# A two-layer decoder on one core: cross-attention queries projected a step sooner, maxima turned in another bank

## Chip, cores and metric

One core of a Trainium2 chip runs the whole program. The metric is the device time of one execution in microseconds. Its engines run side by side, each through its own list of instructions, and meet at semaphores: TensorE (PE, matrix products and transposes), VectorE (DVE), ScalarE (ACT), GpSimd (POOL) and SyncE (SP, which here issues DMA transfers).

## What is computed

Two decoder layers over 16 sequences of 100 rows of width 256, all in float32. Each layer is mixer, cross-attention and mixture of experts, each with a residual and a LayerNorm. The part that matters here is the cross-attention, with 16 heads of 16 and 361 context rows per sequence (layer 1 also has an integer mask over the keys):

```
q = split(x @ wq + bq); k = split(ctx @ wk + bk); v = split(ctx @ wv + bv)
scores = einsum('bhqd,bhkd->bhqk', q, k) / sqrt(16)        # layer 1: where(mask == 0, -inf, scores)
out    = softmax(scores) @ v                               # heads merged
x      = layernorm(x + out @ wo + bo)
```

After it every row of x gets router logits (8 experts in layer 0, 16 in layer 1), of which two are taken.

## The kernel before

The stages follow one another. `cross_attention` (L585) is one function, called twice: as stage `xa0` (layer 0, about 272 to 600 us) and `xa1` (layer 1, with mask, about 1075 to 1430 us). It works on one sequence per "body". Every engine has its own function `body(at)`, and `pipeline` (L103) runs it for i = -3, -2, ... with i as the sequence in hand: bodies up to 3 are written out, 4 to 11 run as two turns of a hardware loop of four bodies each, and 12 and later are written out again. `at.on(k)` says whether sequence i+k exists. So one body does different steps for different sequences.

Matrix products with keys, values and queries are made exact enough by splitting numbers into a high and a low fp32r part ("split"). The order on TensorE is written by hand: a body has eight steps p = 0 to 7 (one per pair of heads), and in each come, in this order,
- `row_scores` (L851) of sequence i+1, queries on partitions, from which VectorE takes the maximum per row and head (`row_max`, L1085, in xa1 L1093);
- `column_scores` (L868 mask, L870) of sequence i, keys on partitions, in units u = 0 to 11 shared out by `UNITS`: 0 and 1 in step 0, 2 in step 1, 3 and 4 in step 2, 5 in step 3, 6 and 7 in step 4. ScalarE takes their exponential (L1027). Sixteen extra rows of the queries hold minus the maximum, so that it is subtracted in the product;
- `outputs` of sequence i-1: PV in step 2 (L969, 96 small products into bank `ps_o`), transposes in 4 and 6 (L975, L980), the output projection with `wo` in 7 (L985), all in `ps_o`;
- `project`, all in bank `ps_p`: keys K0 and K1 of sequence i+3 in steps 0 and 1 (L892), `max_transpose(1, i)` in step 2 (L877), values of i+1 in 3 and 4 (L912), expert ranks and `max_transpose(0, i+1)` in 5 (L925, L926), transpose of x in 6 (L936, L940), query projection of i+3 and router logits in 7 (L949, L954).

How the maxima reach the scores: for heads 0 to 7 (h = 0) and 8 to 15 (h = 1), GpSimd splits them (`split_max`, L759 and L761, tile `xa_nz`), TensorE turns them (`max_transpose`), ScalarE copies them to `xa_nzT` (`take_max`, L1015), and GpSimd multiplies them out over the heads into the extra rows of `xa_qs` (`spread_max`, L772, 16x800). `column_scores` of units 0 and 6 wait for the two spreads.

How a query reaches the scores: `project` step 7, VectorE adds the bias (L1219), GpSimd splits (L793, L795), SP stores to DRAM (L707), and six loads (L718) bring it back packed as `xa_qs`; `row_scores` wait for these. Keys go the same way: ScalarE (L1032), GpSimd `split_keys` (L781, L783), SP (L701), and loads on ScalarE's queue (L1009).

GpSimd's own order in body i: `split_max(1, i)`; query split; `split_keys(0)`; `rstd` (L801); `split_keys(1)`; `spread_max(1, i)`; `xb` (L811); `split_max(0, i+1)`; `spread_max(0, i+1)`; low part of the context (L820); and, for an earlier sequence, two scatters by indirect DMA (L831) that send rows to their expert slots. They wait for `r_slot`, which VectorE works out (L1184, L1186) just behind y, the sum of output projection and residual (L1121). The next body's `split_max(1)` stands behind the scatters.

At the start of a stage VectorE also splits the weights (L1069, L1071) and clears the value tiles (L1073, L1076).

Of the kernel before, what the change touches and what calls it, by code (L numbers as in the profile page):

```python
# [22 lines left out]
F32 = mybir.dt.float32  # L23
# [8 lines left out]
P = 128  # L32
SEQS = 16
ROWS = 100
D = 256
# [549 lines left out]
def cross_attention(nc, dram, name, early, x_in, x_out, kd, qd, routes, xs, mask=None):  # L585
# [15 lines left out]
    x, ctx = early.x, early.ctx  # L601
# [44 lines left out]
    if mask is not None:  # L646
# [14 lines left out]
        "w_hi", "w_lo", "wq", "cr_hi", "cr_lo", "set", "va_set", "qs_set", "ones", "xT_ps", "xT_sb", "q_ps", "q_sb", "q_hi", "q_lo", "xb", "mb", "mbT",  # L661
# [5 lines left out]
    x_landed, c_landed = early.x_landed, early.c_landed  # L667
# [24 lines left out]
    with st.block() as block:  # L692
        @block.sync
        def _(sp):
# [8 lines left out]
            def body(at):  # L703
                i = at.i
                if at.on(2):
                    need(sp, s["q_lo"], i + 3)
                    sp.dma_start(qd_rows[i + 2], qp[at.slot(2, 2)][:, :, :, :].rearrange("p h c n -> p (h c) n").bitcast(F32)).then_inc(q_stored[at.slot(2, 2)], 16)  # L707
                if at.on(3):
                    store_k(0, at)
                if at.on(2):  # L710
# [8 lines left out]
                if at.on(3):  # L719
                    store_k(1, at)  # L720
# [3 lines left out]
                if at.on(4) and not (isinstance(i, int) and i < -2):  # L724
                    need(sp, s["xT_ps"], i + 3)
                    need(sp, s["xb"], i + 3)
                    sp.dma_start(x[at.slot(4, 2)][:, :], x_in[i + 4]).then_inc(x_landed[at.slot(4, 2)], 16)
# [14 lines left out]
        def _(pool):  # L742
# [9 lines left out]
            pool.wait_ge(s["set"], 5 if mask is not None else 4)  # L752

# [9 lines left out]
            def spread_max(h, j, k):  # L763

                need(pool, nzT_sb[h], j + 1)
                if h == 0:
                    need(pool, nz_sb[0], j + 1)
                else:
                    need(pool, k_lo[1], cap(j + 4))
                    need(pool, s["rstd"], j - 1)  # L770
# [14 lines left out]
            def body(at):  # L785
# [3 lines left out]
                if at.on(2):  # L789
                    need(pool, s["q_sb"], i + 3)  # L790
                    if at.on(0):
                        need(pool, q_stored[at.slot(2, 2)], earlier(at, 2, 1, 2))
                    pool.tensor_tensor(qp[at.slot(2, 2)][:, 0, :, :], q[:, :, :], zero[:, :].unsqueeze(2).to_broadcast([P, KC, ROWS]), ALU.add).then_inc(s["q_hi"], 1)  # L793
                    need(pool, s["q_hi"], i + 3)
                    pool.tensor_tensor(qp[at.slot(2, 2)][:, 1, :, :], q[:, :, :], qp[at.slot(2, 2)][:, 0, :, :], ALU.subtract).then_inc(s["q_lo"], 1)  # L795
                if at.on(3):
                    split_keys(0, at)
# [4 lines left out]
                if at.on(3):  # L802
                    split_keys(1, at)
                if at.on(0):
                    if at.on(-4):
                        need(pool, sent[at.slot(-4)], whole(at, -4, 2, 4))
                    spread_max(1, i, at.slot(0))
                if at.on(2):
                    need(pool, x_landed[at.slot(2, 2)], at.landed(2, 2))
                    need(pool, s["y_sb"], i - 1)  # L810
                    pool.tensor_tensor(xb[at.slot(2)][:, :], x[at.slot(2, 2)][:, :], bo[0:ROWS, :], ALU.add).then_inc(s["xb"], 1)  # L811
# [13 lines left out]
                if isinstance(i, int) and i == -4:  # L825
                    pool.tensor_scalar(wq[:, :, :], wq[:, :, :], HD ** -0.5, None, ALU.mult).then_inc(s["wq"], 1)
                    pool.tensor_scalar(bq[:, :], bq[:, :], HD ** -0.5, None, ALU.mult).then_inc(s["wq"], 1)
# [11 lines left out]
        def _(pe):  # L839
# [34 lines left out]
            def max_transpose(h, j):  # L874

                need(pe, nz_sb[h], j + 1)
                pe.transpose(ps_p[0:ONES, 0:ROWS], nz[h][:, :], ident[0:ROWS, 0:ROWS]).then_inc(nz_ps[h], 1)  # L877

            def project(p, at):
                i = at.i  # L880
                if p < 2 and at.on(3):
                    if p == 0:
                        need(pe, s["cr_lo"], i + 4)
                        need(pe, s["q_sb"], i + 3)
# [10 lines left out]
                if p == 2 and at.on(0):  # L895
                    need(pe, k_ev[1], cap(i + 4))
                    need(pe, s["lg"], i - 2)
                    need(pe, nzT_sb[0], i + 1)
# [1442 lines left out]
```

## Time and profile before

| | |
|---|---|
| time, median of 3 runs | 1685.17 us (1683.85 to 1689.04) |
| time of the profiled execution | 1692.39 us |
| its span, first to last instruction | 1690.3 us |
| TensorE busy | 1343.7 us (79%) |
| VectorE busy | 997.2 us (59%) |
| GpSimd busy | 853.7 us (51%) |
| ScalarE busy | 612.7 us (36%) |
| mean granted clock of TensorE | 0.895 |

The shares are means over stages with different limits. A granted clock of 1.00 stands for 2.4 GHz, 0.5 for 1.2 GHz; the 0.895 is the mean of stretches at either. In a timeline row, the bracket at the end tells how long the engine was idle before that instruction and what released it; "issue" is time in which it waited for nothing that the profile shows.

### The profile page before, as it was taken

To read this page: it belongs to the slowest core of one execution; us is meant where nothing else is said; L and a number is where in the kernel's file an instruction comes from. 1 tells how busy PE (TensorE), PEld (TensorE's weight loads), DVE (VectorE), ACT (ScalarE), POOL (GpSimd) and SP (SyncE) were. 2 spreads that over 40 slices of the span, in tenths; PEclk is the share of its full clock that TensorE was granted. 3 is DMA by queue.
4 is the path that set the end of the run, shared out by engine and by line. 5 is a ranking of instruction groups with operands and counts; after the bars stand their busy time and mean duration, and the time that the engine had idled before them with its cause. 6 is when DMAs were issued, how large, how long until landed. Compare 5 with 4: busy or idle time off the path is not lost. (4 is left out here: it accounts for less than half of the span.)

```text
span 1690.3 us, 37864 instructions
## 1 busy us (share of the span) xinstructions
PE 1343.7 (79%) x11474; PEld 1149.1 (68%) x11475; DVE 997.2 (59%) x3183; ACT 612.7 (36%) x1398; POOL 853.7 (51%) x874
## 2 busy tenths in 40 slices
PE   7989984799999727999999789579989994079930
PEld 6878883688888626878788578469878893056620
DVE  3656553577788545333343378467888883365536
ACT  2333331354454421222222279334544442134310
POOL 3443334667777325576860065566776753122246
PEclk9999995899999858999999989689999997589975
DMA  5566666766665263222200042376666641712223
GB/s 153 105 129 132 121 128 153 184 175 180 181 178 149 49 238 141 102 99 99 99 28 28 23 121 66 87 200 177 183 186 161 168 119 46 300 52 79 79 78 106
DMA packets 147618, 214.73 MB, mean 127 GB/s; under 512 B 36304, under 2 KB 134178, under 8 KB 145698
## 3 DMA queue, kind: packets, MB, share of 16 engines
q1 hardware_dynamic: 129078, 142.42, 31.3%
q10 hardware_dynamic: 9216, 35.60, 8.4%
q0 software_dynamic: 9200, 35.17, 6.0%
q8 instruction: 65, 1.06, 0.3%
q14 instruction: 59, 0.48, 0.1%
HBM read 130.71 MB, written 82.38 MB: 126 GB/s over the span
## 5 line engine op out<-in xcount | busy, mean ns | idle before, releaser
L1027 ACT ACTIVATE xa_pT<-xa_ps_t 121x400 f32<-121x400 f32 (+1 forms) x384 | 180.7, 504 | 194.8 <-PE xa_ps_t L870 188.2
L870 PE MATMUL xa_ps_t<-xa_qs,xa_ks 112*121 112x200 f32 (+1 forms) x768 | 157.7, 311 | 13.0 <-POOL xa_qs L772 10.9
L851 PE MATMUL xa_ps_s<-xa_ks,xa_qs 96*100 96x362 f32 x512 | 137.8, 352 | 22.9 <-DMA xa_qs<-qd 14.2
L772 POOL TENSOR_TENSOR xa_qs<-xa_nzT,xa_w_pick 16x800 fp32r<-16x800 f32 x64 | 98.2, 1534 | 100.7 <-ACT xa_nzT L1015 60.9
L870 PEld LDWEIGHTS xa_ps_t<-xa_qs,xa_ks 112*121 112x121 f32 (+1 forms) x768 | 129.3, 190 | 25.2 <-issue 8.1
L1093 DVE CUSTOM_DVE_ANT_0 xa_junk<-xa_ps_s,xa_mb 100x361 bf16<-100x361 f32 x256 | 125.4, 529 | 25.1 <-issue 25.0
L1085 DVE TENSOR_REDUCE xa_nmx<-xa_ps_s 100x2 f32<-100x722 f32 x128 | 115.0, 905 | 37.8 <-PE xa_ps_s L851 36.7
L1429 POOL TENSOR_TENSOR w_split<-w_raw,w_zero 128x6144 fp32r<-128x6144 f32 x7 | 73.0, 10423 | 94.0 <-DVEq L1681 85.5
L1658 DVE TENSOR_TENSOR ff_h<-ff_ps_u,ff_rg 128x512 f32<-128x512 f32 x64 | 44.3, 692 | 121.3 <-PE ff_ps_u L1576 77.8
L1606 PE MATMUL ff_ps_y<-w_split,ff_hT_hi 128*128 x256 | 99.1, 420 | 15.0 <-DVE ff_hT_lo L1662 13.2
L2043 POOL TENSOR_TENSOR ff_rstd<-ff_ve,ff_minus_half 128x1 f32<-128x1 f32 x40 | 30.3, 759 | 146.2 <-DVE ff_ve L2145 146.2
L831 POOL DMA_INDIRECT xs<-xa_xo,r_slot x64 | 65.7, 1027 | 71.1 <-DVE r_slot L1186 61.4
L1431 POOL TENSOR_TENSOR w_split<-w_raw,w_split 128x6144 fp32r<-128x6144 f32 x7 | 94.0, 13429 | 0.6
L1631 ACT ACTIVATE ff_hT_hi<-ff_ps_h 128x512 fp32r<-128x512 f32 x64 | 38.3, 599 | 149.7 <-PE ff_ps_h L1585 149.7
L851 PEld LDWEIGHTS xa_ps_s<-xa_ks,xa_qs 96*100 96x100 f32 x512 | 74.3, 172 | 24.9 <-DMA xa_qs<-qd 14.9
L1576 PE MATMUL ff_ps_g<-w_split,ff_xT_hi 128*128 x256 | 85.1, 414 | 7.2 <-POOL w_split L1431 3.6
L1576 PE MATMUL ff_ps_u<-w_split,ff_xT_hi 128*128 x256 | 81.6, 400 | 0.0
L892 PE MATMUL xa_ps_p<-xa_cr_hi,xa_wkr_hi 128*128 128x362 f32 x128 | 53.4, 417 | 33.3 <-POOL xa_cr_lo L820 27.1
L1626 ACT ACTIVATE ff_rg<-ff_ps_g 128x512 f32<-128x512 f32 x64 | 38.3, 598 | 103.9 <-PE ff_ps_g L1576 103.9
L969 PE MATMUL xa_ps_o<-xa_pT,xa_va 121*32 121x100 f32 (+1 forms) x3072 | 73.0, 250 | 0.6 <-DVE xa_y L1121 0.6
L1607 PE MATMUL ff_ps_y<-w_split,ff_hT_lo 128*128 x256 | 72.4, 283 | 0.0
L317 POOL TENSOR_TENSOR sa_qm<-sa_qT,sa_hm 128x800 f32<-128x800 f32 x32 | 48.1, 1523 | 47.0 <-DVE sa_qT L531 47.0
(310 smaller groups left out, 3949.5 us busy)
## 6 DMA issues: line engine op xcount, KB each, us to landing
xa_ks<-kd ACTq DMA_DIRECT2D x192, 181.0 KB, 4.0
xs<-sa_zeros SPq DMA_DIRECT2D x16, 1664.0 KB, 10.7
kd<-xa_kp SPq DMA_DIRECT2D x64, 362.0 KB, 3.5
w_raw<-in_ff_w POOLq DMA_DIRECT2D x7, 3072.0 KB, 10.8
xa_ctx<-in_ctxT SPq DMA_DIRECT2D x32, 361.0 KB, 4.2
xa_qs<-qd SPq DMA_DIRECT2D x192, 50.0 KB, 2.2
ff_x<-xs SPq DMA_DIRECT2D x72, 128.0 KB, 2.0
xs<-ff_y SPq DMA_DIRECT2D x72, 128.0 KB, 1.7
```

Of the source, the lines that this page charges most:

```text
L772: pool.tensor_tensor(qs[k][rows, h, :, :, :].rearrange("p r g n -> p (r g) n"), nzT[h][rows, :].unsqueeze(1).to_broadcast([ONES, 8, ROWS]) ...
L851: done = pe.matmul(ps_s[0:ROWS, 2 * (p % 2) + r, 0:KEYS_EVEN], qs[at.slot(1)][0:PACK, p // 4, r, p % 4, :], ks[k][0:PACK, p, :], start=Tru ...
L870: done = pe.matmul(ps_t[0:kn, u % 2, g * 2 * ROWS:(g + 1) * 2 * ROWS], ks[k][0:PACK + ONES, 2 * t + g, k0:k0 + kn], qs[at.slot(0)][0:PACK ...
L969: done = pe.matmul(ps_o[g * VW:(g + 1) * VW, j * ROWS:(j + 1) * ROWS], va[prv][0:kn, k, h, :], pT[prv][0:kn, h, k, :], start=k == 0, stop= ...
L1027: act.activation(pT[at.slot(0, 2)][0:kn, 4 * t:4 * t + 4, c, :], ps_t[0:kn, u % 2, 0:QUAD].rearrange("p (h n) -> p h n", h=4), ACT.Exp).th ...
L1085: dve.tensor_reduce(nmx[k][:, 2 * p:2 * p + 2], ps_s[0:ROWS, 2 * (p % 2):2 * (p % 2) + 2, 0:KEYS], AX.X, ALU.max, negate=True).then_inc(s[ ...
L1093: done = dve.tensor_tensor_reduce(junk[:, 2 * (p % 2) + r, :], ps_s[0:ROWS, 2 * (p % 2) + r, 0:KEYS], mb[k][:, :], -1.0, -2.0 * MASKED, AL ...
L1429: pool.tensor_tensor(hi, raw, self.zero[:, :].to_broadcast([P, self.width]), ALU.add).then_inc(self.hi_done, 1)
L1431: pool.tensor_tensor(lo, raw, hi, ALU.subtract).then_inc(ready, 1)
L1576: done = pe.matmul(bank[:, :], xT[nx][par][:, c, :], gu[:, at, nw, m, c, k * HALF:(k + 1) * HALF], start=c == 0 and nx == nw, stop=c == KC ...
L1606: pe.matmul(ps_y[:, :].rearrange("p (n d) -> p n d", n=2), hT[0][:, q, :], down[:, at_post, :, q, :], start=q == 0, stop=False)
L1607: done = pe.matmul(ps_y[:, 0:D], hT[1][:, q, :], down[:, at_post, 0, q, :], start=False, stop=q == FC - 1)
```

## The change

- The x transpose and the query projection run for sequence i+4 in body i instead of i+3, so the pipelines of TensorE, VectorE and ScalarE begin one body earlier (`pipeline(..., 4, 3, 4, ...)`). x is kept in four buffers, and loaded for i+6. GpSimd splits the query of i+3 in body i, SP stores it, and the packed loads of sequence i+2 come first in SP's body. K0 of a sequence waits until the query of the sequence behind it is evicted (`q_sb` i+4).
- The factor 1/sqrt(16) is no longer multiplied into `wq` on GpSimd at the start; VectorE applies it as it evicts the query (`scalar_tensor_tensor`). The bias is scaled on GpSimd, earlier.
- `max_transpose(1, i)` moves from step 2 (behind PV, bank `ps_p`) to step 1, ahead of column unit 2, into bank `ps_o`; it also waits for `y_sb`. `take_max(1, i)` on ScalarE moves ahead of the eviction of K1. PV waits for `nzT_sb[1]`.
- `spread_max(1, i)` on GpSimd moves ahead of `split_keys(1)`.

The diff, without its unchanged lines but for a few and without the list of semaphore names:

```diff
...
-    x, ctx = early.x, early.ctx
+    x, ctx = early.x + [st.sb(f"x{k}", [ROWS, D]) for k in (2, 3)], early.ctx
...
-    x_landed, c_landed = early.x_landed, early.c_landed
+    x_landed, c_landed = early.x_landed + [st.sem(f"x_landed{k}") for k in (2, 3)], early.c_landed
...
-                    need(sp, s["q_lo"], i + 3)
-                    sp.dma_start(qd_rows[i + 2], qp[at.slot(2, 2)][:, :, :, :].rearrange("p h c n -> p (h c) n").bitcast(F32)).then_inc(q_stored[at.slot(2, 2)], 16)
-                if at.on(3):
-                    store_k(0, at)
-                if at.on(2):
...
+                    need(sp, s["q_lo"], i + 4)
+                    sp.dma_start(qd_rows[i + 3], qp[at.slot(3, 2)][:, :, :, :].rearrange("p h c n -> p (h c) n").bitcast(F32)).then_inc(q_stored[at.slot(3, 2)], 16)
+                    store_k(0, at)
...
-                if at.on(4) and not (isinstance(i, int) and i < -2):
+                if at.on(6):
...
-                    sp.dma_start(x[at.slot(4, 2)][:, :], x_in[i + 4]).then_inc(x_landed[at.slot(4, 2)], 16)
+                    sp.dma_start(x[at.slot(6)][:, :], x_in[i + 6]).then_inc(x_landed[at.slot(6)], 16)
...
+            pool.tensor_scalar(bq[:, :], bq[:, :], HD ** -0.5, None, ALU.mult).then_inc(s["bq"], 1)
...
-                    need(pool, k_lo[1], cap(j + 4))
+                    need(pool, s["q_lo"], cap(j + 4))
+                    need(pool, k_lo[0], cap(j + 4))
...
                     split_max(1, i, at.slot(0, 2))
-                if at.on(2):
-                    need(pool, s["q_sb"], i + 3)
-                    if at.on(0):
-                        need(pool, q_stored[at.slot(2, 2)], earlier(at, 2, 1, 2))
-                    pool.tensor_tensor(qp[at.slot(2, 2)][:, 0, :, :], q[:, :, :], zero[:, :].unsqueeze(2).to_broadcast([P, KC, ROWS]), ALU.add).then_inc(s["q_hi"], 1)
-                    need(pool, s["q_hi"], i + 3)
-                    pool.tensor_tensor(qp[at.slot(2, 2)][:, 1, :, :], q[:, :, :], qp[at.slot(2, 2)][:, 0, :, :], ALU.subtract).then_inc(s["q_lo"], 1)
...
+                    need(pool, s["q_sb"], i + 4)
+                    if at.on(1):
+                        need(pool, q_stored[at.slot(3, 2)], earlier(at, 3, 1, 2))
+                    pool.tensor_tensor(qp[at.slot(3, 2)][:, 0, :, :], q[:, :, :], zero[:, :].unsqueeze(2).to_broadcast([P, KC, ROWS]), ALU.add).then_inc(s["q_hi"], 1)
+                    need(pool, s["q_hi"], i + 4)
+                    pool.tensor_tensor(qp[at.slot(3, 2)][:, 1, :, :], q[:, :, :], qp[at.slot(3, 2)][:, 0, :, :], ALU.subtract).then_inc(s["q_lo"], 1)
                     split_keys(0, at)
...
-                if at.on(3):
-                    split_keys(1, at)
...
                     spread_max(1, i, at.slot(0))
+                if at.on(3):
+                    split_keys(1, at)
...
-                    need(pool, x_landed[at.slot(2, 2)], at.landed(2, 2))
+                    need(pool, x_landed[at.slot(2)], at.landed(2))
...
-                    pool.tensor_tensor(xb[at.slot(2)][:, :], x[at.slot(2, 2)][:, :], bo[0:ROWS, :], ALU.add).then_inc(s["xb"], 1)
+                    pool.tensor_tensor(xb[at.slot(2)][:, :], x[at.slot(2)][:, :], bo[0:ROWS, :], ALU.add).then_inc(s["xb"], 1)
...
-                if isinstance(i, int) and i == -4:
-                    pool.tensor_scalar(wq[:, :, :], wq[:, :, :], HD ** -0.5, None, ALU.mult).then_inc(s["wq"], 1)
-                    pool.tensor_scalar(bq[:, :], bq[:, :], HD ** -0.5, None, ALU.mult).then_inc(s["wq"], 1)
...
             def max_transpose(h, j):
...
-                pe.transpose(ps_p[0:ONES, 0:ROWS], nz[h][:, :], ident[0:ROWS, 0:ROWS]).then_inc(nz_ps[h], 1)
+                pe.transpose((ps_p, ps_o)[h][0:ONES, 0:ROWS], nz[h][:, :], ident[0:ROWS, 0:ROWS]).then_inc(nz_ps[h], 1)
...
                 if p < 2 and at.on(3):
...
-                        need(pe, s["q_sb"], i + 3)
+                        need(pe, s["q_sb"], i + 4)
...
-                if p == 2 and at.on(0):
-                    need(pe, k_ev[1], cap(i + 4))
-                    need(pe, s["lg"], i - 2)
-                    need(pe, nzT_sb[0], i + 1)
-                    max_transpose(1, i)
                 if p in (3, 4) and at.on(1):
...
-                        need(pe, nzT_sb[1], i + 1)
+                        need(pe, s["lg"], i - 2)
+                        need(pe, nzT_sb[0], i + 1)
...
                             pe.wait_ge(s["w_lo"], 2)
...
-                    need(pe, nzT_sb[1], cap(i + 1))
...
-                if p == 6 and (at.on(3) or at.on(-2)):
+                if p == 6 and (at.on(4) or at.on(-2)):
...
-                    if at.on(3):
-                        need(pe, x_landed[at.slot(3, 2)], at.landed(3, 2))
+                    if at.on(4):
+                        need(pe, x_landed[at.slot(4)], at.landed(4))
...
-                            done = pe.transpose(ps_p[:, c * ROWS:(c + 1) * ROWS], x[at.slot(3, 2)][:, c * P:(c + 1) * P], ident[0:ROWS, 0:ROWS])
+                            done = pe.transpose(ps_p[:, c * ROWS:(c + 1) * ROWS], x[at.slot(4)][:, c * P:(c + 1) * P], ident[0:ROWS, 0:ROWS])
...
                     done.then_inc(s["xT_ps"], 1)
-                if p == 7 and (at.on(3) or at.on(-2)):
-                    need(pe, s["xT_sb"], i + 4)
-                    if at.on(3):
-                        if isinstance(i, int) and i == -3:
-                            pe.wait_ge(s["wq"], 2)
+                if p == 7 and (at.on(4) or at.on(-2)):
+                    need(pe, s["xT_sb"], i + 5)
+                    if at.on(4):
...
+                    need(pe, nzT_sb[1], cap(i + 1))
...
+                        if p == 1:
+                            need(pe, s["y_sb"], at.i - 1)
+                            max_transpose(1, at.i)
                         for u in UNITS[p]:
...
                         outputs(p, at)
...
-            pipeline(pe, SEQS, 3, 3, 4, body, ring=4)
+            pipeline(pe, SEQS, 4, 3, 4, body, ring=4)
...
-                act.activation(nzT[h][PACK:PACK + ONES, :], ps_p[0:ONES, 0:ROWS], ACT.Copy).then_inc(nzT_sb[h], 1)
+                act.activation(nzT[h][PACK:PACK + ONES, :], (ps_p, ps_o)[h][0:ONES, 0:ROWS], ACT.Copy).then_inc(nzT_sb[h], 1)
...
+                    if p == 1 and at.on(0):
+                        take_max(1, i)
                     if p < 2 and at.on(3):
...
-                    if p == 2 and at.on(0):
-                        take_max(1, i)
...
-                    if p == 6 and (at.on(3) or at.on(-2)):
-                        need(act, s["xT_ps"], i + 4)
-                        need(act, s["q_ps"], i + 3)
-                        c0, c1 = 0 if at.on(3) else KC, 2 * KC if at.on(-2) else KC
+                    if p == 6 and (at.on(4) or at.on(-2)):
+                        need(act, s["xT_ps"], i + 5)
+                        need(act, s["q_ps"], i + 4)
+                        c0, c1 = 0 if at.on(4) else KC, 2 * KC if at.on(-2) else KC
...
-                need(dve, s["q_ps"], i + 4)
+                need(dve, s["q_ps"], i + 5)
...
-                    if p == 7 and at.on(3):
-                        if isinstance(i, int) and i == -3:
-                            dve.wait_ge(s["wq"], 2)
-                        need(dve, s["q_ps"], i + 4)
-                        need(dve, s["q_lo"], i + 3)
-                        dve.tensor_tensor(q[:, :, :], ps_p[:, 0:KC * ROWS].rearrange("p (c n) -> p c n", c=KC),
-                                          bq[:, :].unsqueeze(2).to_broadcast([P, KC, ROWS]), ALU.add).then_inc(s["q_sb"], 1)
+                    if p == 7 and at.on(4):
+                        if isinstance(i, int) and i == -4:
+                            dve.wait_ge(s["bq"], 1)
+                        need(dve, s["q_ps"], i + 5)
+                        need(dve, s["q_lo"], i + 4)
+                        dve.scalar_tensor_tensor(q[:, :, :], ps_p[:, 0:KC * ROWS].rearrange("p (c n) -> p c n", c=KC), HD ** -0.5,
+                                                 bq[:, :].unsqueeze(2).to_broadcast([P, KC, ROWS]), ALU.mult, ALU.add).then_inc(s["q_sb"], 1)
...
-            pipeline(dve, SEQS, 3, 3, 4, body, ring=4)
+            pipeline(dve, SEQS, 4, 3, 4, body, ring=4)
...
```

## Rows read from the trace of the kernel before

**Rows 1.** Head of the page.
```profile
span 1690.3 us, 37864 instructions
```

**Rows 2.** Windows: length, busy time per engine (instructions), clock, DMA share, GB/s.
```profile
456.53:474.05 17.52, 16.42 (x198) 14.69 (x197) 13.76 (x37) 8.84 (x22) 13.44 (x18) 1.00 0.68 180
1312.90:1331.60 18.70, 17.91 (x209) 16.28 (x208) 17.51 (x72) 8.88 (x22) 13.82 (x18) 1.00 0.66 165
575.20:582.30 7.10, 6.84 (x34) 6.01 (x35) 1.58 (x7) 3.49 (x9) 0.00 (x0) 0.54 0.00 0
1251.26:1276.41 25.15, 20.52 (x209) 18.78 (x209) 17.31 (x76) 9.04 (x22) 15.89 (x21) 0.86 0.56 148
```

**Rows 3.** Waits of TensorE, 391 to 526 us: total us, times, longest.
```profile
PE xa_ps_t L870 <- POOL xa_qs L772: 5.5, 8, 0.9
```

**Rows 4.** Timeline, body 9 of xa0, TensorE and GpSimd: start, us, engine, line, operation.
```profile
467.26 1.11 PE L985 MATMUL xa_ps_o<-xa_w_wo,xa_oT 128*100 128x256 f32 x4 [0.16 <-ACT xa_oT L1054]
...
469.54 1.06 POOL L831 DMA_INDIRECT xs<-xa_xo,r_slot  x1 [0.77 <-DVE r_slot L1186]
...
471.62 0.36 PE L870 MATMUL xa_ps_t<-xa_qs,xa_ks 112*119 112x200 f32 x2
...
472.21 0.20 POOL L761 TENSOR_TENSOR xa_nz<-xa_nmx,xa_nz 100x8 f32<-100x8 f32 x1
...
476.26 0.26 PE L877 MATMUL xa_ps_p<-xa_w_ident,xa_nz 100*16 100x100 f32 x1
...
477.97 1.53 POOL L772 TENSOR_TENSOR xa_qs<-xa_nzT,xa_w_pick 16x800 fp32r<-16x800 f32 x1 [0.23 <-POOL xa_kp L783]
...
479.63 0.56 PE L870 MATMUL xa_ps_t<-xa_qs,xa_ks 112*121 112x200 f32 x3 [0.69 <-POOL xa_qs L772]
```

**Rows 5.** Timeline, body 0 of xa0, TensorE.
```profile
322.72 0.67 PE L870 MATMUL xa_ps_t<-xa_qs,xa_ks 112*121 112x200 f32 x4 [1.22 <-POOL xa_qs L772]
```

**Rows 6.** Timeline, bodies 13 to 15 of xa0, TensorE and GpSimd.
```profile
539.84 0.46 PE L870 MATMUL xa_ps_t<-xa_qs,xa_ks 112*119 112x200 f32 x2
...
541.98 0.20 POOL L761 TENSOR_TENSOR xa_nz<-xa_nmx,xa_nz 100x8 f32<-100x8 f32 x1
...
553.19 0.57 PE L851 MATMUL xa_ps_s<-xa_ks,xa_qs 96*100 96x362 f32 x2 [1.25 <-DMA xa_qs<-qd]
...
575.15 1.13 PE L870 MATMUL xa_ps_t<-xa_qs,xa_ks 112*121 112x200 f32 x4 [3.46 <-POOL xa_qs L772]
```

**Rows 7.** Timeline, bodies 13 and 15 of xa1, TensorE and GpSimd.
```profile
1366.45 0.38 PE L868 MATMUL xa_ps_t<-xa_mbT,xa_maskid 119*119 119x400 bf16 x1
...
1368.49 0.20 POOL L761 TENSOR_TENSOR xa_nz<-xa_nmx,xa_nz 100x8 f32<-100x8 f32 x1
...
1402.48 0.38 PE L868 MATMUL xa_ps_t<-xa_mbT,xa_maskid 121*121 121x400 bf16 x1 [2.00 <-POOL xa_qs L772]
```

**Rows 8.** Timeline, starts of xa0 and xa1, TensorE and VectorE.
```profile
276.19 0.64 PE L892 MATMUL xa_ps_p<-xa_cr_hi,xa_wkr_hi 128*128 128x362 f32 x1 [16.49 <-POOL xa_cr_lo L820]
...
279.96 0.18 DVE L1076 MEMSET xa_va<- 121x48 f32 x2
...
300.67 0.62 PE L851 MATMUL xa_ps_s<-xa_ks,xa_qs 96*100 96x362 f32 x1 [5.56 <-DMA xa_qs<-qd]
...
1079.66 0.64 PE L892 MATMUL xa_ps_p<-xa_cr_hi,xa_wkr_hi 128*128 128x362 f32 x1 [10.13 <-POOL xa_cr_lo L820]
...
1104.37 0.93 PE L851 MATMUL xa_ps_s<-xa_ks,xa_qs 96*100 96x362 f32 x2 [5.82 <-DMA xa_qs<-qd]
```

**Rows 9.** DMA issues, 290.5 to 292.05 us: KB, median us to landing.
```profile
xa_ks<-kd ACTq DMA_DIRECT2D x3, 181.0 KB, 4.3
```

**Rows 10.** Groups by line, VectorE: busy us, mean ns, idle before.
```profile
L1219 DVE TENSOR_TENSOR xa_q<-xa_ps_p,xa_w_bq 128x200 f32<-128x200 f32 x32 | 11.7, 366 | 35.1 <-PE xa_ps_p L949 26.9 <-PE xa_ps_p L954 8.1
...
L1928 DVE SCALAR_TENSOR_TENSOR rec_gated<-rec_tgate,rec_state 128x200 f32<-128x200 f32 x16 | 5.7, 359 | 0.1
```

**Rows 11.** Timeline, loop edge in body 7 of xa1, TensorE.
```profile
1268.60 0.62 PE L851 MATMUL xa_ps_s<-xa_ks,xa_qs 96*100 96x362 f32 x1 [3.80 <-issue]
```

More of the change, by code:

```diff
@@ L660, in cross_attention @@
     s = {n: st.sem(n) for n in (
-        "w_hi", "w_lo", "wq", "cr_hi", "cr_lo", "set", "va_set", "qs_set", "ones", "xT_ps", "xT_sb", "q_ps", "q_sb", "q_hi", "q_lo", "xb", "mb", "mbT",
+        "w_hi", "w_lo", "bq", "cr_hi", "cr_lo", "set", "va_set", "qs_set", "ones", "xT_ps", "xT_sb", "q_ps", "q_sb", "q_hi", "q_lo", "xb", "mb", "mbT",
         "scores", "nmax", "st", "exp", "o_ps", "oT_sb", "otr_ps", "rden", "o_sb", "oT2_ps", "oT2_sb", "y_ps", "y_sb", "stat", "mv", "ve", "rstd", "xo",
```

## Prediction

> **What bounds the kernel now.** I read four views: the page's head, the windows by stretch, the waits of TensorE, and the timelines of bodies 9, 13, 14 and 15 on TensorE and GpSimd. The head gives a span of 1690.3 us [rows 1]. The change touches only the two cross-attention stages, xa0 (about 272 to 600 us) and xa1 (about 1075 to 1430 us). One body handles one sequence. In its steady stretch TensorE is busy 16.42 of 17.52 us in xa0, and 17.91 of 18.70 us in xa1, where VectorE is busy 17.51 us as well; GpSimd has four or five us to spare in either [rows 2]. So in the middle only two things can pay: fewer TensorE instructions (the change takes none away) and shorter TensorE waits. The one wait that returns is that for `spread_max` of heads 8 to 15: 5.5 us in 8 bodies [rows 3].
>
> The whole span of the profiled execution is 1690.3 us, its time 1692.39, 7.2 above the median of 1685.17. I sum differences and add them to the median.
>
> **Where the wait comes from (body 9 of xa0).** `wo` of the body before ends at 467.26 + 1.11 = 468.37. Its result is added, routed to slots, two scatters go through GpSimd (the first starts at 469.54), and only then does `split_max(1)` run, whose second half ends at 472.21 + 0.20 = 472.41, 4.04 us after `wo` [rows 4]. TensorE turns these maxima at 476.26, after PV, GpSimd spreads them from 477.97 to 479.50, and TensorE, wanting column unit 6, idles 0.69 us till 479.63 [rows 4].
>
> **Part 1: transpose earlier, spread between the key splits.** The transpose is asked for ahead of column unit 2, which TensorE reaches at 471.62 today [rows 4]. The maxima are ready at 472.41: TensorE now waits 0.79, plus some 0.06 for the semaphore, 0.85 us, at a place where it waits for nothing today. In return the spread is over long before column unit 6: −0.69. Net +0.15. I made the same subtraction for bodies 4 to 12: the eight others give 0.33 to 1.01 us of new stall against 0.23 to 0.86 of old. The nine new ones, less some 0.1 each that the later key projection took up behind an eviction, come to 0.2 us more than the nine old ones together. The transpose itself (0.26 us [rows 4]) is only moved. What may come on top: everything behind the stall in body steps 1 to 4 starts 0.8 us later, VectorE's part too, which at 13.76 of 17.52 us busy has slack but not at each place. Bounds: 0 and 0.2 us per body, so 0 to +1.8; I take +0.9.
>
> In xa1 the same subtraction gives a stall of 0.5 to 0.6 in five of the nine bodies, 1.2 in one, none where the maxima are early, against old spread waits of 0.2 to 0.4. VectorE, at 17.51 of 18.70 us, takes part of it up by making TensorE wait less for it later: I take +0.5 (bounds −1 and +3).
>
> Body 0 of xa0 waits 1.22 us for the spread at 322.72 [rows 5]; its new stall would be 0.3: −0.9. In xa1 the like wait is 0.43: −0.4.
>
> **Part 2: the tail.** In bodies 13 to 15 there is less other work, so TensorE reaches column unit 2 sooner after `wo`, while the 4 us chain through the scatters stays. Body 13, xa0: TensorE is there at 539.84, the maxima at 541.98 + 0.20 = 542.18 [rows 6]. Stall 2.34, and since no spread wait stands there today, hardly anything comes back (0.1 to 0.2): +2.2. Body 14, the same subtraction: 556.23 − 554.56, +1.5 with what the transpose in step 2 costs taken off. (The wait of 1.25 us for the query load at 553.19 [rows 6] goes away with the earlier load, but only brings TensorE to the transpose sooner, where the end of the chain does not move: worth 0.) Body 15 waits 3.46 us for the spread at 575.15 [rows 6]; its maxima come some 2 us after TensorE asks, so the wait is split in two and shortened: −0.5. Sum +3.2. xa1: body 13 gives 1368.49 + 0.20 − 1366.45 = 2.24 [rows 7], I take +2.0; body 14 by the same subtraction +1.35; body 15 stalls 3.6 anew and saves the 2.00 at 1402.48 [rows 7], with 0.8 of hidden work between: +0.8. Sum +4.15.
>
> **Part 3: queries one step sooner.** The projection of sequence i+4 (`need q_sb i+4` ahead of K0) takes in steady state the very place of that of i+3: same instructions, same order on TensorE, ScalarE, VectorE. On GpSimd the query split stays where it was, and the load of the packed queries now goes first in SP's queue and waits for a store of a body ago: 0 in the middle, since no body of 4 to 12 waits for it ([rows 3] holds the waits of that stretch, and no load of `xa_qs` cost one; the cover is a whole body of 17.5 us). What it should bring is at the start. Today the first row scores wait 5.56 us in xa0 and 5.82 in xa1 for the query load [rows 8]. But K0 of sequence 0, which starts at 276.19 today, must now wait for VectorE to evict the first query, and VectorE stands in its start-up memsets until 279.96 + 0.18 [rows 8], then evicts in 0.37 [rows 10]: 280.6, so K0 starts 4.5 us late. The key loads, from 290.6 on, take 4.3 us from issue to landing (median, [rows 9]); the last of sequence 0's land about 296.3 today and would land at 300.8. Row scores: 300.67 before, 300.8 after, 0. In xa1 the memsets end 1.8 us after K0's start of 1079.66 (at 1081.50), so K0 slips 2.45, the keys land at about 1102, before the 1104.37 of today's row scores [rows 8]: −2.3. Bounds for the two together: −11.4 (both waits vanish) and +4.5 (the K slip passes straight through); the value is near the row of the key loads.
>
> **Part 4: the scale.** Two GpSimd multiplications at the start go (one stays as the bias), behind the weights' arrival, off the path. The query eviction turns from a two-operand add into a scale-and-add. Nearest rows of the same shape: 366 ns against 359 ns [rows 10]. 32 × −7 ns: 0.
>
> **The clock.** After the 3.46 us wait at 575.15 the granted clock of 575.20 to 582.30 is 0.54 [rows 2, 6], half speed for most of it; no drop followed the 2.00 at 1402.48 or the 1.25 at 553.19. A half-speed stretch there took 6.6 us for what took 4.9 in xa1: 1.6 us. The new stalls of 2.2 to 2.4 in both bodies 13 lie between, nearer to the harmless one; I add half of one drop, +0.8 (bounds 0 and +6.4, four stalls). The Trainium skill ("TensorE: Matmul & The Clock Gate", section "Part 1: The HAM clock gate") says that half speed is the default state and that activity lifts it. By that rule idleness brought in on purpose is charged twice; it speaks against this change and is the rival "clock" below. The trace agrees in its 0.54.
>
> **Sum.** Start −2.3; bodies 0 −1.3; middle +0.2 +0.9 +0.5 = +1.6; tails +7.35; clock +0.8. Together +6.15 us: span 1696.5 and 1698.5 by the profiled execution, **1691.3** on the median. A change of 0.3%, 5.06 us, is about what a measurement of this kernel tells from none.
>
> **The rivals.**
> *Not slower: the loop edge.* Body 7 of xa1 takes 25.15 us against 18.70, at a granted clock of 0.86 [rows 2], because row scores start 3.80 us late at 1268.60, waiting for nothing the profile shows ("issue") [rows 11]. It falls at the end of a loop turn. If the shifted instruction stream does not meet it, −6.45, and with the smaller ones (1.74 and some half clock at the edge of body 11) about −9: 1682. It decides from −6.2 on. For: the change alters each engine's code. Against: same number of turns and as many instructions per turn, and such a gap can come back anywhere.
> *Maxima early enough.* If GpSimd had the maxima before TensorE asks, the old spread waits are pure gain: −6.2 in bodies 4 to 12 of xa0, about −2.5 in xa1, −1.3 in bodies 0, −5.5 in bodies 15, less 2.3 at the start, which is −17.8 at the most: 1667 to 1675. It would need the 4.04 us chain 0.8 us shorter, and nothing removed stands in it.
> *Spread wait stays.* If GpSimd reaches the spread late anyway (behind the query split), both waits stand in each body: +0.7 × 8 more: 1697. Against: the spread itself takes 1.53 us [rows 4], and the second key split no longer stands ahead of it.
> *Clock.* Drops in both tails, bodies 13 to 15: +6.4 in place of +0.8: 1697.
> *Nothing moves.* The start gains nothing, and the tail stalls are taken up by VectorE's chain, which ends the bodies anyway: 1685 to 1688.
>
> **Chances.** Forecast (1688 to 1695) 0.42, clock 0.12, spread stays 0.08, nothing moves 0.16, loop edge 0.12, early maxima 0.10. The likeliest one's own range is 1687 to 1696. Reaching to both sides until 0.2 is left out: 1678 to 1699. Slower than 1690.2: two thirds of the forecast, clock and spread, 0.28 + 0.20, and 0.02 of the rest: 0.50. Faster than 1680.1: early maxima and two thirds of the loop edge: 0.18. The same: 0.32.
>
> **What the profile after would show.** `L877` for the second heads ahead of column unit 2, with a wait for `xa_nz` of about 0.8 us in xa0's bodies 4 to 12 and 2.2 or more in bodies 13 and 14; no wait of column unit 6 for the spread; K0 of sequence 0 at about 280.7 and 1082.1, waiting for VectorE; first row scores at about 300.8 and 1102; no wait for a query load. The prediction is wrong if the scatters no longer stand in front of the maxima, if the loop-edge gap goes, or if the key loads of the start land sooner than 4.3 us after issue.

## Result and profile after

The changed kernel is slower: 1708.1 us median of 8 runs (1697.48 to 1719.86) against 1689.28 of 8 runs of the kernel before, a ratio of 1.0112 (95% interval 1.0072 to 1.0153). That is +19 us where +6.15 was forecast. The profiled executions have spans of 1704.2 and 1690.3 us, 13.9 apart; the 5 us by which the medians differ more are not located here.

To see where these 13.9 us lie, I took the start of the PV products (L969, now L959) of every body in both traces; the gap between two of them is one period. The numbers are worked out from the timeline of TensorE.

| stretch | before | after | difference | forecast |
|---|---|---|---|---|
| up to the first PV of xa0 | 336.69 | 333.67 | −3.0 | −0.9 |
| xa0, PV of body 1 to body 12 | 189.65 | 188.30 | −1.35 | +1.1 |
| xa0, PV of body 12 to 16 (tail) | 55.94 | 63.73 | +7.8 | +3.2 |
| last PV of xa0 to first of xa1 | 558.95 | 558.88 | −0.1 | −2.7 |
| xa1, PV of body 1 to body 12 | 211.84 | 208.54 | −3.3 | +0.5 |
| xa1 tail | 54.90 | 68.72 | +13.8 | +4.15 |
| rest | 282.33 | 282.36 | 0 | 0 |

The forecast's +0.8 for the clock belongs to the tails. So in this pair of traces everything but the tails got faster by 7.7 us, and the two tails lost 21.6.

How far can one trace be trusted? The run filler below differs from the kernel after in bodies 13 to 15 of the two stages alone. It has its first PV at 336.05 us, 555.5 us in the fourth row and 290.2 in the last. Rows 1, 4 and 7 thus wander by several us between traces of the same code there, and the −3.0 us of the first row is not a gain that the change is shown to have made. The middle of xa0 is steadier (188.0 to 188.4 in the three traces filler, t_only and va_later, 189.3 in q_only, where the maxima are turned late), and so are the tails (64.0 and 68.1 in va_later, which has the same tails as after; 54.5 and 54.1 in q_only).

The windows of the kernel after show the tails (columns as in [rows 2]): the first line is a body from the middle of xa0, then bodies 12, 13 and 14 of xa0 and body 13 of xa1. Each goes from the PV products of its body to those of the next, so the next body's turn of the maxima falls into it.

```profile
452.97:470.27 17.30, 16.14 (x198) 14.62 (x197) 13.46 (x37) 8.97 (x22) 13.61 (x18) 1.00 0.66 182
521.97:539.60 17.63, 13.61 (x176) 12.09 (x175) 12.49 (x36) 7.33 (x19) 10.50 (x15) 0.95 0.61 152
539.60:557.39 17.79, 14.20 (x175) 12.99 (x174) 12.76 (x36) 7.13 (x19) 7.25 (x11) 0.88 0.31 81
557.39:576.38 18.99, 14.60 (x169) 13.16 (x169) 11.13 (x35) 7.26 (x19) 6.42 (x10) 0.77 0.08 20
1371.85:1391.77 19.92, 16.59 (x188) 15.46 (x187) 14.13 (x70) 7.24 (x18) 7.30 (x11) 0.84 0.31 80
```

A middle body now takes 17.30 us where it took 17.52 [rows 2]. A tail body, with fewer TensorE instructions, takes longer than a middle one. Two things are to be seen: TensorE is busy for only 13.6 to 16.6 us of each, and the granted clock, the last number but two, has gone from 1.00 to as low as 0.77. The same three periods of xa0 took 14.93, 14.73 and 13.00 us before, all at 1.00. Only the fourth and last one was long before, 13.27 us at 0.74 with the wait of 3.46 us [rows 6] in it; it now takes 9.32.

The waits of TensorE over the whole kernel after: the spread's wait [rows 3] is gone, and this stands in its place.

```profile
PE xa_ps_o L873 <- POOL xa_nz L760: 26.5, 22, 4.0
```

Where one comes from is seen in the timeline of body 14 of xa0, TensorE and GpSimd (the answer to [rows 4] and [rows 6]):

```profile
549.56 1.11 PE L975 MATMUL xa_ps_o<-xa_w_wo,xa_oT 128*100 128x256 f32 x4
...
552.30 1.05 POOL L827 DMA_INDIRECT xs<-xa_xo,r_slot  x1 [2.56 <-DVE r_slot L1179]
...
555.01 0.20 POOL L760 TENSOR_TENSOR xa_nz<-xa_nmx,xa_nz 100x8 f32<-100x8 f32 x1
...
555.36 0.32 PE L873 MATMUL xa_ps_o<-xa_w_ident,xa_nz 100*16 100x100 f32 x1 [3.25 <-POOL xa_nz L760]
```

`wo` ends at 550.67, the second scatter runs from 553.66 to 554.67, the maxima are ready at 555.21, 4.54 us after `wo`, and TensorE has idled 3.25 us for them. The 96 PV products that follow at 557.39 take 4.23 us instead of 2.28: half clock. In body 15 the wait is 3.90 us in xa0 and 3.98 in xa1.

The clock fell in body 13 of xa0 too, behind a shorter wait. TensorE idled 1.25 us ahead of the row scores at 534.58 ("issue") and then 1.87 us for the maxima:

```profile
537.74 0.25 PE L873 MATMUL xa_ps_o<-xa_w_ident,xa_nz 100*16 100x100 f32 x1 [1.87 <-POOL xa_nz L760]
```

The window right behind these two ran at half clock from end to end:

```profile
537.98:541.36 3.38, 3.38 (x53) 3.19 (x55) 2.24 (x5) 1.66 (x4) 2.21 (x3) 0.50 0.05 17
```

At the stage starts, K0 and the first row scores (the answer to [rows 8]):

```profile
282.65 0.64 PE L888 MATMUL xa_ps_p<-xa_cr_hi,xa_wkr_hi 128*128 128x362 f32 x1 [5.88 <-issue]
...
302.84 0.90 PE L847 MATMUL xa_ps_s<-xa_ks,xa_qs 96*100 96x362 f32 x2 [1.37 <-DMA xa_ks<-kd]
...
1079.30 0.57 PE L927 MATMUL xa_ps_p<-xa_w_ident,xa_x 100*128 100x100 f32 x2 [6.19 <-PEq L181]
...
1105.27 0.90 PE L847 MATMUL xa_ps_s<-xa_ks,xa_qs 96*100 96x362 f32 x2 [0.93 <-DMA xa_ks<-kd]
```

The 5.56 and 5.82 us for the query load are gone and the key load is what comes last. Both stages begin later in this trace. The stage ahead of xa0, self-attention, leaves TensorE at 261.09 for 259.70, 1.4 us later. The one ahead of xa1 leaves it at 1079.30 − 6.19 = 1073.11 for 1079.66 − 10.13 = 1069.53 [rows 8], 3.6 us later. Counted from there, the first row scores came 0.8 us later in xa0 and 2.7 us sooner in xa1.

### The profile page after: what moved, and what is told of

Read it like the earlier page. It is cut to its first block and busy times, and to the rows that moved or that the text cites. A ratio compares the mean times of both kernels' runs of the same rounds, so it can differ in the third digit from the quotient of the medians.

```text
span 1704.2 us, 37863 instructions
## 1 busy us (share of the span) xinstructions
PE 1349.1 (79%) x11474; PEld 1156.3 (68%) x11475; DVE 987.1 (58%) x3183; ACT 616.5 (36%) x1400; POOL 852.0 (50%) x872
## 5 line engine op out<-in xcount | busy, mean ns | idle before, releaser
L847 PE MATMUL xa_ps_s<-xa_ks,xa_qs 96*100 96x362 f32 x512 | 139.3, 355 | 17.0 <-issue 10.6
L959 PE MATMUL xa_ps_o<-xa_pT,xa_va 121*32 121x100 f32 (+1 forms) x3072 | 81.5, 266 | 1.5 <-DVE xa_y L1114 0.9
L959 PEld LDWEIGHTS xa_ps_o<-xa_pT,xa_va 121*32 121x32 f32 (+1 forms) x3072 | 74.1, 119 | 4.6 <-issue 1.6
## 6 DMA issues: line engine op xcount, KB each, us to landing
w_raw<-in_ff_w POOLq DMA_DIRECT2D x7, 3072.0 KB, 10.6
```

The costliest lines, as they stand in the source:

```text
L847: done = pe.matmul(ps_s[0:ROWS, 2 * (p % 2) + r, 0:KEYS_EVEN], qs[at.slot(1)][0:PACK, p // 4, r, p % 4, :], ks[k][0:PACK, p, :], start=Tru ...
L959: done = pe.matmul(ps_o[g * VW:(g + 1) * VW, j * ROWS:(j + 1) * ROWS], va[prv][0:kn, k, h, :], pT[prv][0:kn, h, k, :], start=k == 0, stop= ...
```

## Experiments

Every ratio is against the kernel before on the same chip. "Tails" are the PV starts of body 12 to body 16, in xa0 and xa1: 55.9 / 54.9 us before, 63.7 / 68.7 after. Theory A is that the early request for the maxima makes the tails; theory B that the query projection, gone from body 12, does, since it was cover. The clock is a question of its own inside either.

**t_only.** The kernel before with these lines in place of the turn in step 2 (and with the ScalarE, GpSimd and wait lines that go with them):

```diff
+                        if p == 1:
+                            need(pe, s["y_sb"], at.i - 1)
+                            max_transpose(1, at.i)
```

> The kernel before with the transpose of the second maxima moved to step 1 (bank ps_o) and the spread ahead of the second key split, queries left alone. Measure of a tail: start of the PV products of body 12 (the twelfth PV counted from 0 is the eleventh gap) to the last PV start; before 55.9 us in xa0 and 54.9 in xa1, after 63.7 and 68.7. Theory A (the early request for the maxima causes the whole of it): tails of 62 to 65 and 66 to 70 us, TensorE at a granted clock below 0.9 in them, whole time 12 to 22 us above before. Theory B (the query projection, which left body 12 and so took cover away, causes half or more): tails of 58 to 60 us in both, whole time 5 to 9 us above before.

Measured: ratio 1.0070 (1.0043 to 1.0097), tails 63.0 / 64.8, middle of xa0 188.4 us. Theory A holds for 7.1 + 9.9 = 17.0 of the 21.6 us; the tail of xa1 and the whole (+0.70%, 11.8 us) stay just under what it expected. In the middle of xa0 the gain comes from the transpose: 188.4 us here, 189.3 in q_only, 189.65 before. In xa1 it does not: 209.85 us here and 207.24 in q_only, against 211.84 before and 208.54 after.

**q_only.** The kernel after with the transpose and spread put back:

```diff
-                        if p == 1:
-                            need(pe, s["y_sb"], at.i - 1)
-                            max_transpose(1, at.i)
...
+                if p == 2 and at.on(0):
...
+                    max_transpose(1, i)
```

> The kernel after with the transpose back in step 2 (bank ps_p, behind PV) and the spread behind the second key split: only the queries are projected a step sooner. Theory A: tails of 55 to 57 us as before, the first stage's start 3 us sooner as in after, whole time 0 to 6 us below before. Theory B: tails of 58 to 62 us, whole time 5 us or more above before.

Measured: ratio 0.9995 (0.9974 to 1.0017), tails 54.5 / 54.1. By itself the query half shortens the tails by 2.3 us; the wait of 1.25 us for the query load at 553.19 [rows 6] is gone from them. Under the early transpose it costs: 63.7 − 63.0 and 68.7 − 64.8, 4.6 us between the traces of after and t_only. Theory B is a small part, and only through A.

**tail_back.** The kernel after, with bodies 12 to 15 turning the maxima in step 2:

```diff
-                        if p == 1:
+                        if p == 1 and not late_turn(at.i):
...
+                if p == 2 and at.on(0) and late_turn(i):
...
+                    max_transpose(1, i)
```

> The kernel after, but in the written-out bodies 12 to 15 the maxima are turned in step 2 behind PV as in before. Theory A: the tails return to 55 to 57 us and the gains of the middle (1.4 and 3.3 us) and of the start stay: 4 to 9 us below before, about 21 below after. Theory B: tails of 58 us or more.

Measured: ratio 0.9969 (0.9949 to 0.9989), tails 53.8 / 54.2. Four bodies in each stage made the difference between 1.0112 and 0.9969.

**filler.** The kernel after, with work for TensorE where it idles, its results read by nobody:

```diff
+                            if isinstance(at.i, int) and at.i >= 13:
+                                for _ in range(8):
+                                    pe.matmul(ps_o[0:ROWS, 0:D], oT2[:, 0, :], wo[:, 0, :], start=True, stop=True)
                             max_transpose(1, at.i)
```

> The kernel after with eight products of 100x256 that nobody reads, written to ps_o ahead of the turned maxima in bodies 13 to 15 (about 2.2 us at full clock, in time in which TensorE waits today). If half clock is a large share of the tail's cost (theory A with the clock): granted clock above 0.95 in the tails, tails of 60 to 61 and 63 to 65 us, 5 to 9 us below after. If the cost is waiting alone: tails unchanged at 63.7 and 68.7 or a little longer, time as after.

Measured: ratio 1.0046 (1.0029 to 1.0064), tails 58.9 / 62.9. The windows of bodies 13 and 14 in xa0 and of body 13 in xa1:

```profile
542.22:558.67 16.45, 16.06 (x192) 14.18 (x191) 13.04 (x36) 7.14 (x19) 7.27 (x11) 1.00 0.33 89
558.67:574.98 16.31, 15.26 (x186) 13.15 (x185) 11.44 (x35) 7.14 (x19) 6.48 (x10) 1.00 0.07 20
1366.34:1383.83 17.49, 17.49 (x203) 15.88 (x203) 14.39 (x70) 7.15 (x19) 7.33 (x11) 1.00 0.34 90
```

Eight products, sixteen instructions, more in a body (the counts differ by 15 to 17, as a trace can miss some) and 1.3 to 2.7 us less time, with the granted clock at 1.00 in both tails from end to end. The body 12 windows are longer, 18.07 for 17.63 us in xa0. The tails fall by 4.8 + 5.8 = 10.6 us, more than expected, and the time by 1.0112 − 1.0046 = 0.66%, 11 us. The products took 3.62 us each time and not 2.2, 21.7 us in six bodies, which is more than the 17.1 us of waiting for the maxima that they stand in. So they cost something themselves: at least 10.6 us of the tails of after is the clock, about half of the 21.6 us, and at most 11.0 us more than before is waiting. The division is not exact, as the last body of xa0 had a half-clock stretch before as well. The Trainium skill ("TensorE: Matmul & The Clock Gate", section "Part 1: The HAM clock gate") says that activity lifts the throttle; the run agrees, since work of no use, put where TensorE idled, brought 0.88 and 0.77 to 1.00.

**late_scatter.** The kernel after, on GpSimd:

```diff
                     split_max(1, i, at.slot(0, 2))
+                if at.on(-4):
+                    need(pool, s["slot"], i - 3)
+                    for k in both:
+                        pool.indirect_dma_start(xs, ...
...
-                if at.on(-3):
-                    need(pool, s["slot"], i - 2)
```

> The kernel after, with the two scatters of a sequence on GpSimd issued one body later, behind the split of the second maxima instead of ahead of it. Theory A (the maxima are late because they queue behind wo, slots and two scatters, some 2.4 us of scatter issue and the wait for the slots): the wait of the turned maxima falls from 26.5 us to under 5, granted clock in the tails back to 1.00, tails of 54 to 57 us in both stages, and about 20 us below after, if the spread, which now stands behind the scatters and waits for their landing, does not become late in its place. Rival (the maxima are late because VectorE has not reduced the last row scores): the waits stay above 15 us and the tails above 60.

Measured: ratio 0.9917 (0.9886 to 0.9948), tails 54.7 / 57.6. All that is left of the wait for the maxima in `ps_o`, and what comes in its place:

```profile
PE xa_ps_t L864 <- POOL xa_qs L772: 2.1, 1, 2.1
PE xa_ps_t L866 <- POOL xa_qs L772: 1.8, 2, 1.5
...
PE xa_ps_o L873 <- POOL xa_nz L760: 0.4, 2, 0.2
```

In body 14 of xa0 `wo` ends and the maxima are ready 0.73 us later, not 4.5:

```profile
544.74 1.11 PE L975 MATMUL xa_ps_o<-xa_w_wo,xa_oT 128*100 128x256 f32 x4
...
546.38 0.20 POOL L760 TENSOR_TENSOR xa_nz<-xa_nmx,xa_nz 100x8 f32<-100x8 f32 x1
546.93 1.05 POOL L792 DMA_INDIRECT xs<-xa_xo,r_slot  x1 [0.35 <-DVE r_slot L1179]
```

The rival, VectorE as the cause, falls. The kernel is 1.0112 − 0.9917 = 1.95%, 33 us, below after, where about 20 were expected, of which the two tails give 20.2 in the traces. The middle of xa0 gains as well (185.4 us for 188.3). One expectation missed: the granted clock of the tails is 0.90 and 0.94, not 1.00. In xa0 half clock followed an "issue" wait of 1.51 us at 530.15. The place of two scatters in GpSimd's order decided whether this change was a loss or a gain.

**tailback_va** and **va_later.** On VectorE, behind the first query's eviction instead of ahead of it (in tail_back and in the kernel after):

```diff
+                    if p == 7 and isinstance(i, int) and i == -4:
+                        for t in va:
+                            dve.memset(t[:, :, :, :], 0.0).then_inc(s["va_set"], 1)
```

> tail_back with the clearing of the value tiles put behind the eviction of the first query on VectorE. If the first keys wait for VectorE's clearing (it ends at 282.15 in the trace of after, K0 starts at 282.65), K0 starts about 3 us sooner in each stage, the key loads land 3 us sooner, and the whole is 2 to 5 us below tail_back. Rival: the first row scores are then held by something else (the context's low part, stores), gain under 1 us per stage.

> The kernel after with only the clearing of the value tiles put behind the eviction of the first query. Expected as in tailback_va: K0 of both stages about 3 us sooner than in after, 2 to 5 us below after; tails unchanged at 63 to 69 us with the half clock.

Measured: tailback_va 0.9930 (0.9903 to 0.9957), va_later 1.0057 (1.0031 to 1.0084), tails 64.0 / 68.1 in the latter. In tailback_va the query is evicted at 278.69 and K0 starts at 279.15, 3.5 us before tail_back; the row scores start at 299.03 for 302.23.

```profile
279.15 0.64 PE L892 MATMUL xa_ps_p<-xa_cr_hi,xa_wkr_hi 128*128 128x362 f32 x1 [2.26 <-issue]
```

So the first keys did wait for VectorE's clearing, though the profile names it "issue". The intervals overlap a little in both pairs, va_later and after, tailback_va and tail_back: the traces show the mechanism, the times only its sign.

**before_late_scatter.** The same move of the scatters in the kernel before.

> The kernel before with the scatters behind the split of the second maxima. There the maxima are turned in step 2 and the 0.7 us wait of column unit 6 for the spread comes from GpSimd's order. If the spread is late because the maxima are, this wait goes (5.5 us in eight bodies) and the kernel is 4 to 8 us faster; if it is late because the spread's own place behind both key splits and the scatters' landing is late, it stays or grows, 0 to 5 us slower.

Measured: ratio 0.9912 (0.9880 to 0.9944), tails 52.3 / 58.1. It gains as much as late_scatter does, without the change. That is some 15 us, where 4 to 8 were expected. The spread wait went from 10.9 to 5.5 us:

```profile
PE xa_ps_t L870 <- POOL xa_qs L772: 5.5, 10, 1.8
```

So more than half of the gain is not explained by that wait, and its cause stays open. The tail of xa1 is longer than before, 58.1 for 54.9, not shorter.

**late_tail.** The kernel after with the scatters late only from body 13 on:

```diff
-                if at.on(-3):
+                if at.on(-3) and not (isinstance(i, int) and i >= 12):
...
+                if isinstance(i, int) and i >= 13 and at.on(-4):
```

> The kernel after, with the scatters put behind the split of the second maxima only from body 13 on. If the tails alone carry the loss and the scatters alone carry the tails: tails of 55 to 58 us, bodies 1 to 11 as in after (17.3 us, wait of 0.85 for the maxima in each), whole time 0 to 5 us below before, some 20 below after. If the middle gave late_scatter its gain: 5 us or more slower than late_scatter.

Measured: ratio 0.9966 (0.9944 to 0.9987), tails 51.0 / 56.8, wait for the maxima 9.1 us in 16 places, none over 0.9. The same as tail_back: the tails carry the whole loss, and the scatters carry the tails. It is 0.5% slower than late_scatter, with intervals that just touch; that was the sign named for the middle having a share in late_scatter's gain, so it has one too.

**late_va, q_late_va, tb_late_va.** Late scatters and later clearing on the kernel after, on q_only and on tail_back.

> late_scatter and va_later together. The first took 33 us off after (ratios 1.0112 and 0.9917), the second 9; they act in different stretches, so their gains should add but for noise: 3 to 6 us below late_scatter, ratio 0.988 to 0.991.

> q_only with the late scatters and the later clearing: the maxima are turned in step 2 as before. If the early turn is worth its 0.15 us a body in the middle, this is 2 to 4 us slower than late_va; if the late scatters take over that gain (before_late_scatter 0.9912 against late_scatter 0.9917), the same within 0.3%.

> late_va with the maxima of bodies 12 to 15 turned in step 2 again. Tails: tail_back 53.8 and 54.2 us, late_scatter 54.7 and 57.6, so 0 to 4 us below late_va, ratio 0.987 to 0.990, unless the spread then waits for the scatters' landing in body 15.

Measured: 0.9894 (0.9869 to 0.9919), 0.9903 (0.9876 to 0.9930) and 0.9886 (0.9856 to 0.9916); medians 1671.76, 1671.07 and 1669.73 us against 1689.41. They beat both kernels by more than their intervals and cannot be told from each other, so whether the early transpose is worth anything once the scatters are late stays open. The expected order (tb_late_va lowest) is that of the ratios, but not shown. Their traces differ in gaps at loop edges (below) as much as in what was changed.

## Why the prediction was wrong

**The mechanism held, its price did not.** "Maxima asked for ahead of column unit 2, while the chain through the scatters stays" is what the trace shows, in the bodies named, and it makes the kernel slower. The step that failed is the clock term. The prediction took the stalls as nearer to the harmless 2.00 us than to the 3.46 us of [rows 6] and added +0.8 us, half of one drop. filler measured 10.6. It sized each stall by the net delay, 2.2 or 1.5 us, but TensorE idles for the gross one: in body 14 the earlier query load brought TensorE to the transpose 1.25 us sooner, which moved no end (as forecast) but made one idle stretch of 3.25 us out of a 1.25 and a 1.67, and body 15 idles 3.90 where one wait of 3.46 stood later. Nor did the two rows that it went by part harmless from harmful: in body 13 of xa0 half clock followed 1.25 and 1.87 us of idling, in xa1 an "issue" wait of 2.08 us at 1366.20, while the single 2.00 of [rows 7] had cost nothing. In place of four drops at most there were six, three in each tail, where the two tails before had one. The rival "clock" named the right mechanism and bound, +6.4, and that bound too was short; PV itself, the longest run of products, fell into the slow stretches (4.23 for 2.28 us in body 14).

**The waits in the tails: +7.35 forecast, at most +11.0 measured (filler at a clock of 1.00).** In xa0 the sum was good, +3.2 against +3.0, but in part by luck: by body it is +3.1, +1.7 and −1.9 against the forecast +2.2, +1.5 and −0.5. In xa1 it was short: +4.15 against +8.0, of which 1.8 us is an "issue" wait ahead of body 13's row scores (1359.70 in filler) that stands in after (2.08) and t_only (1.25) too and in no tail of before. The query projection's leaving body 12, which the prediction priced at 0 in the middle and forgot in the tail, is the 4.6 us between after and t_only.

**The middle: +1.6 forecast, −4.6 in the traces.** The stall was forecast at 0.85 us a body; the waits of TensorE from 384 to 522 us, the answer to [rows 3], have it at 0.6 in each of eight:

```profile
PE xa_ps_o L873 <- POOL xa_nz L760: 4.9, 8, 0.9
```

The old wait of 0.7 went as forecast. The second-order loss on VectorE (+0.9) did not come. TensorE's busy time per body fell too, 16.42 to 16.14 us with 198 instructions in each. It comes with the early turn, as it is 16.08 us in t_only and 16.42 in q_only; what in it does so is not separated. In xa1 0.9 of the 3.3 us is the loop edge, and the rest is no more than such stretches differ by: filler, tail_back and va_later, with the same middle, have 208.35, 209.36 and 212.18 us, q_only, without the early turn, has 207.24. There no gain of the change is shown.

**The start.** K0 was forecast at 280.7 and is at 282.65, 281.3 with the 1.4 us of the later stage start taken off: right, and for the cause given, as va_later shows. In xa1 it was forecast at 1082.1 and is at 1085.58, 1082.0 with the 3.6 us taken off. Row scores of xa0, counted from the stage's start: forecast 0, measured +0.8 (filler +2.1). Of xa1: forecast −2.3, measured −2.7 (filler −0.6). So this part held, within what two traces of one code differ by. At the first PV it is lost in the clock. From the first row scores to the first PV, xa0 takes 30.83 us at a granted clock of 0.95 where it took 36.02 at 0.84, and xa1 39.31 us at 0.79 where it took 36.86 at 0.87. The change does not decide which: filler, with the same code up to there, has

```profile
301.58:336.05 34.47, 31.25 (x168) 27.00 (x168) 20.62 (x28) 13.30 (x30) 24.33 (x33) 0.82 0.76 205
```

and t_only, with the queries of before, has 31.27 us at 0.93. The first PV of xa0, 3.0 us sooner in after, was the luck of this trace.

**The rivals.** "Loop edge": the gap of body 7 in xa1 stayed in every version.

```profile
1268.95 0.92 PE L847 MATMUL xa_ps_s<-xa_ks,xa_qs 96*100 96x362 f32 x2 [3.68 <-issue]
```

"Maxima early enough" became true when late_scatter shortened the chain: tails down by 9.0 + 11.2 us, as its condition said. "Spread wait stays" and "nothing moves" are out. "The scale" at 0: no trace contradicts it.

## What to carry to other kernels

A request that is moved ahead must be checked where the pipeline drains, not only in the steady body: there the cover is gone while the chain behind the request keeps its length, and 8 of 32 bodies lost 21.6 us. Size an idle stretch of TensorE by its whole length, not by the delay it adds, and give the clock wide bounds: all four waits of 3.2 us and more in the tails of after came with half clock, but so did some of 1.5 to 2.1 us, while a 2.00 did not. Compare a stretch with the same stretch of other runs that share its code before calling its difference a gain: here 3 us at a stage's start was luck. Look at what stands ahead of the wanted value in the other engine's queue first: moving two scatters behind a 0.5 us split was worth more than the change, and needed nothing of it.

## Not expected of the hardware

Useless products paid for themselves: 3.62 us of filler in each of six bodies made the kernel 11 us faster than without; the granted clock in the tails stayed at 1.00.

At the edges of the hardware loop TensorE idles for reasons that the profile calls "issue": 3.80 us in before, 3.68 in after, between 22.7 and 25.2 us of period in body 7 of xa1 in all fourteen traces. Others wander: two traces (late_tail, late_va) have periods of 22.74 and 23.29 us in body 7 of xa0 where the rest have 17 to 18. This is as large as the intervals here, and its cause was not tried.
